# Attention times mixture of experts: probabilities times values dealt over two column halves of the TensorE array

**Profile.** How to read it: one execution, slowest core, us unless ns; L and a number is a source line. 1 busy time by engine, 2 the same in 40 slices (tenths; PEclk the granted TensorE clock), 3 DMA queues, 4 the chain that set the end, 5 groups by cost and what they waited for, 6 DMA issues and landing times.

```text
span 1773.9 us, 33037 instructions
## 1 busy us (share of the span) xinstructions
PE 1408.0 (79%) x7752; PEld 635.7 (36%) x7753; DVE 993.8 (56%) x2322; ACT 687.7 (39%) x1253; POOL 577.3 (33%) x733
## 2 busy tenths in 40 slices
PE   4488995788888888888688888888888888898566
PEld 2333331222222222222244444444444444444222
DVE  5499994666666665666444444444444434444387
ACT  2443202555455554645433333333333333333221
POOL 2443200000000000000146666666666656566400
PEclk9999996999999999999989999999999989999888
DMA  6272102554646556464687777777777767755676
GB/s 203 98 264 77 48 0 70 177 179 151 196 151 185 170 173 182 149 197 143 208 272 166 167 167 190 171 164 167 166 167 167 166 160 166 185 106 106 102 210 197
DMA packets 145035, 283.11 MB, mean 160 GB/s; under 512 B 17360, under 2 KB 75472, under 8 KB 136304
## 3 DMA queue, kind: packets, MB, share of 16 engines
q1 hardware_dynamic: 109168, 198.89, 35.1%
q0 software_dynamic: 35840, 83.91, 24.8%
HBM read 168.51 MB, written 114.03 MB: 159 GB/s over the span
## 4 chain that ended last, share of the span: by engine, by line
issue 28%; POOL 17%; PE 16%; DMA 15%; DVE 9%; SPq 8%; ACT 3%; POOLq 2%; DVEq 1%; ACTq 0%
PE bank L707 8%; DMA xT_all<-in_L_ffn_w_down_dram 6%; POOL y_sum L1474 6%; DMA y_sum<-scratch,idx_y 6%; POOL scratch L1459 5%; POOL idx L1456 4%; DVE o_all L1164 3%; PE bank L598 3%; PE bank L670 2%; ACT scratch L896 2%; POOL idx_y L1469 2%; SPq L458 1%; SPq L456 1%; SPq L443 1%; SPq L440 1%
## 5 line engine op out<-in xcount | busy, mean ns | idle before, releaser
L598 PE MATMUL bank<-xT_all,scratch 128*128 x2400 | 490.5, 348 | 11.1 <-DMA xT_all<-w_parts 10.7
L707 PE MATMUL bank<-scratch 128*33 128x512 f32 (+3 forms) x768 | 296.3, 495 | 64.1 <-ACT scratch L896 45.4
L1295 DVE TENSOR_SCALAR scratch<-bank,slot_w 128x512 f32<-128x512 f32 x160 | 120.0, 750 | 357.5 <-DMA y_sum<-scratch,idx_y 352.1
L1474 POOL DMA_INDIRECT y_sum<-scratch,idx_y x160 | 257.1, 1607 | 175.0 <-POOL idx_y L1469 116.3
L1208 DVE CUSTOM_DVE_ANT_0 scratch<-bank,scratch 128x1024 f32<-128x1024 f32 (+7 forms) x256 | 188.9, 755 | 179.0 <-PE bank L670 178.6
L598 PEld LDWEIGHTS bank<-xT_all,scratch 128*128 128x128 f16 x2400 | 230.3, 100 | 143.9 <-issue 28.3
L896 ACT ACTIVATE scratch<-bank,k_bias 128x1024 f32<-128x1024 f32 (+7 forms) x256 | 185.0, 735 | 213.2 <-PE bank L691 211.7
L1459 POOL DMA_INDIRECT scratch<-x_parts,idx x160 | 162.3, 1014 | 133.4 <-POOL idx L1456 121.1
L1446 POOL TENSOR_SCALAR_AFFINE_SELECT scratch<-scratch 128x1024 f32<-128x1024 f32 x16 | 16.7, 1042 | 566.6 <-ACT scratch L870 566.6
L946 ACT ACTIVATE scratch<-scratch 128x128 f16<-128x128 f32 x160 | 49.7, 311 | 381.4 <-DVE scratch L1276 381.4
L936 ACT ACTIVATE scratch<-bank 128x1024 f16<-128x1024 f16 x160 | 162.8, 1018 | 38.1 <-PE bank L748 35.5
(11 more groups left out here) (169 smaller groups left out, 1704.2 us busy)
## 6 DMA issues: line engine op xcount, KB each, us to landing
w_parts<-xT_all SPq DMA_DIRECT2D x32, 1280.0 KB, 5.8
xT_all<-w_parts SPq DMA_DIRECT2D x32, 1280.0 KB, 7.3
xT_all<-in_L_ffn_w_gate_dram SPq DMA_DIRECT2D x32, 384.0 KB, 6.5
xT_all<-in_L_ffn_w_up_dram SPq DMA_DIRECT2D x32, 384.0 KB, 7.1
y_sum<-scratch SPq DMA_DIRECT2D x4, 2176.0 KB, 16.5
qk_parts<-scratch SPq DMA_DIRECT2D x64, 128.0 KB, 1.8
xT_all<-in_L_ffn_w_down_dram SPq DMA_DIRECT2D x32, 256.0 KB, 6.8
xT_all<-in_L_ffn_w_down_dram SPq DMA_DIRECT2D x64, 128.0 KB, 5.6
```

The lines of the kernel that those rows point to most:

```text
L598: ins = pe.matmul(o, aT(i), b(j), start=first and k == 0, stop=last and k == 2, **kw)
L707: ins = pe.matmul(bank[0:HD + 1, 6 + half, a - half * 512:512], v_cur[l % 2][:, j, :], pr[j % 2][:, a - j * P:z - j * P], start=(j == 0), ...
L1295: dve.tensor_scalar(ysb[s], bank[:, 4 + s, :], slot_w[:, bass.ds(g2 * 2 + s, 1)], None, ALU.mult)\
L1474: pool.indirect_dma_start(y_sum[s], bass.IndirectOffsetOnAxis(ap=idx_y[s][:, :].bitcast(U32), axis=0), ysb[s], None, compute_op=ALU.add).t ...
```

**Starting point.**

- time, median of 3 runs: 1779.79 us (1779.57 to 1782.44)
- profiled execution, its span: 1773.9 us
- TensorE matmul busy, whole span: 1408.0 us (79%)
- VectorE / ScalarE / GpSimd busy: 993.8 / 687.7 / 577.3 us
- mean granted TensorE clock: 0.957

**Computes.**

```python
xn = _layernorm(x, axis=-1)
# attention, on xn
scores = jnp.einsum('bqhd,bkhd->bhqk', q, k) * scale
scores = jnp.where(causal[None, None], scores + bias[None], NEG)      # bias: slope of the head * (key - query)
attn = jax.nn.softmax(scores, axis=-1)
out = jnp.einsum('bhqk,bkhd->bqhd', attn, v).reshape(b, s, d)         # the change acts here
s = out @ out_w.T + out_b
# mixture of experts, on xn: out of 32 experts the 8 of largest router probability
h = silu(xn @ w_gate[e]) * (xn @ w_up[e]);   acc += h @ w_down[e] * w_e[:, None]
x = x + s * silu(acc)
```

**Modification.** Query block i of a pair now goes to column half i % 2 of the array: even blocks land on PSUM partitions 0 to 32, odd ones on 64 to 96, of one bank, at column (i // 2) * 128. Each key block j takes one matmul for either half (the last key block one only), whose moving operand is every second block of 128 queries. A pair's sums fill one bank instead of two, banks 6 and 7 alternate between pairs, and the first `values` of a pair waits for the copy of the pair before the last. The copy moves 97 partitions x 512 instead of 33 x 1024, and the sums and denominators go out in two DMAs each instead of one each. The last stage reads them in the order of the halves.

```diff
-    o_dram = nc.dram_tensor("o_sums", [D, T], F32, kind="Internal").ap()
-    den_dram = nc.dram_tensor("o_dens", [H, T], F32, kind="Internal").ap()
+    o_dram = nc.dram_tensor("o_sums", [D, 2, T // 2], F32, kind="Internal").ap()
+    den_dram = nc.dram_tensor("o_dens", [H, 2, T // 2], F32, kind="Internal").ap()
...
-            v, at = carve(at, [P, S]); o_sb.append(v)
+            v, at = carve(at, [P, S // 2]); o_sb.append(v)
...
+        COL = 64
+        def paired(g, q):
+            return g * 2 + (q % 2 * (NT // 2) + q // 2)
...
             def store_head(h, b):
-                tok = slice(b * S, (b + 1) * S)
-                sp.wait_ge(o_out, h * 2 + (b + 2))
-                sp.dma_start(o_dram[bass.ds(h * HD, HD), tok], o_sb[b][0:HD, :]).then_inc(o_st[b], 16)
-                sp.dma_start(den_dram[bass.ds(h, 1), tok], o_sb[b][HD:HD + 1, :]).then_inc(o_st[b], 16)
+                tok = slice(b * S // 2, (b + 1) * S // 2)
+                sp.wait_ge(o_out, h * 2 + (b + 3))
+                for r in range(2):
+                    at_ = r * COL
+                    sp.dma_start(o_dram[bass.ds(h * HD, HD), r, tok], o_sb[b][at_:at_ + HD, :]).then_inc(o_st[b], 16)
+                    sp.dma_start(den_dram[bass.ds(h, 1), r, tok], o_sb[b][at_ + HD:at_ + HD + 1, :])\
+                        .then_inc(o_st[b], 16)
...
                 if j == 0:
                     pe.wait_ge(v_ok, n + 1)
                     pe.wait_ge(o_out, n + 1)
-                for half in range(2):
-                    a, z = max(j * P, half * 512), (half + 1) * 512
-                    if a < z:
-                        ins = pe.matmul(bank[0:HD + 1, 6 + half, a - half * 512:512], v_cur[l % 2][:, j, :],
-                                        pr[j % 2][:, a - j * P:z - j * P], start=(j == 0),
-                                        stop=(j == 4 * half + 3))
+                for r in range(2):
+                    i = j + (j + r) % 2
+                    if i < QT:
+                        p_ = pr[j % 2].rearrange("p (k q) -> p k q", q=P)[:, i - j:QT - j:2, :]
+                        ins = pe.matmul(bank[r * COL:r * COL + HD + 1, 6 + l % 2, i // 2 * P:512], v_cur[l % 2][:, j, :],
+                                        p_, start=(j == 0), stop=(j == QT - 2 + r))
                 ins.then_inc(pv_done, 1)
...
-            dve.sem_inc(o_out, 1)
+            dve.sem_inc(o_out, 2)
...
             def take_output(n, h, b):
                 dve.wait_ge(pv_done, n * QT + (QT + 2))
-                dve.wait_ge(o_st[b], h * 32 + 32)
-                dve.tensor_copy(o_sb[b][0:HD + 1, :], bank[0:HD + 1, 6:8, :].rearrange("p a k -> p (a k)"))\
-                    .then_inc(o_out, 1)
+                dve.wait_ge(o_st[b], h * 64 + 64)
+                dve.tensor_copy(o_sb[b][0:COL + HD + 1, :], bank[0:COL + HD + 1, 6 + b, :]).then_inc(o_out, 1)
...
-                dve.tensor_tensor(on[s], o_T[:, :, bass.ds(t * P, P)], rb[q], ALU.mult).then_inc(on_ok, 1)
+                dve.tensor_tensor(on[s], o_T[:, :, bass.ds(paired(g, q) * P, P)], rb[q], ALU.mult).then_inc(on_ok, 1)
```

More of the change, by code:

```diff
@@ L384, in _ @@
                 sp.sem_inc(out_st[s], 16)
-                sp.sem_inc(o_st[s], 32)
+                sp.sem_inc(o_st[s], 64)
                 sp.sem_inc(x16_st[s], 16)
@@ L492, in _ @@
             for b in range(B):
[L493 to L498, removed]
+                sp.wait_ge(o_st[b], 64 * H + 64)
+            sp.dma_start(o_T, o_dram.rearrange("(c p) r t -> p c (r t)", p=P)).then_inc(ot_ld, 16)
+            sp.dma_start(rden[:, :], den_dram.rearrange("h r (a k) -> (h r a) k", k=NR)).then_inc(den_ld, 16)
+            sp.wait_ge(o_out, HEADS + 2)
             sp.wait_ge(w_st, E * 16 + 16)
@@ L526, in load_early @@
                 for k in range(P // HD):
-                    rows = rden_dram.rearrange("(c q) t -> q c t", c=C)[k:k + 1, :, bass.ds(t * P, P)]\
+                    rows = rden_dram.rearrange("(c q) t -> q c t", c=C)[k:k + 1, :, bass.ds(paired(g, q) * P, P)]\
                         .broadcast_to([HD, C, P])
@@ L737, in _ @@
             four_heads(H // 2 - 1, True)
-            pe.wait_ge(o_out, HEADS + 1)
+            pe.wait_ge(o_out, HEADS + 2)
             def turn_block(g4, q):
@@ L954, in step @@
                     hidden_hi(b + 2, s)
-            act.wait_ge(o_out, HEADS + 1)
+            act.wait_ge(o_out, HEADS + 2)
             take_block(0, 0)
```

**Outcome.** Change in run time: +0.89%.

| | before | after |
|---|---|---|
| time, median of 4 runs each | 1780.93 us (1779.57 to 1782.44) | 1796.53 us (1792.24 to 1800.12) |
| ratio to before, 95% interval | | 1.0089 (1.0067 to 1.0111) |
| span of the profiled execution | 1773.9 us | 1796.6 us |
| TensorE matmul busy | 1408.0 us | 1377.6 us |
| first to last start of the matmuls of `values` | 295.3 to 878.4 us | 296.6 to 898.8 us |

The kernel became slower by 0.9%, some 16 us, while TensorE did less. The added time lies in attention: from the first to the last matmul of `values` it is 583.1 us before and 602.2 us after, 19.1 us more.

The account below looks back on a forecast made before the run. The prediction took a ring through memory, 18.3 us per pair, to bound attention, so only key blocks 4 and 5 paid: 0.35 us per pair, 11 us in 32, 1780 - 11 = 1769 us, between 1756 and 1782 us.

Parts of the forecast that it names:

- a ring through memory: In attention, a repeating chain from weights landing through ScalarE, TensorE and SyncE to the next weights load, one turn per pair.
- the ring's turn: One turn of that attention chain, put at 18.3 us, beside a mean of 18.4 us per pair.
- buys nothing: In attention, shorter first key blocks and no copy wait help only pairs where TensorE is behind, nothing beyond the ring's turn.
- The gain by the overlap: In `values`, both array halves work at once; blocks 4 and 5 save 0.35 us per pair, 11 us in 32.
- the time of three: In `values`, four passes of half the columns take about three passes' time: block 4 from 1.05 to 0.8 us.
- the sum: The forecast total: 1780 us less 11 us, from 0.35 us per pair on key blocks 4 and 5, gives 1769 us.
- the prediction's likeliest case: For the whole kernel, partial overlap of the array halves in `values`: 11 us faster, 1769 us.
- its case of full overlap: In `values`, fully concurrent halves would save 0.7 us per pair, giving 1757 us.
- The wait for the copy of the sums: TensorE's wait in attention, 14.6 us of idle in 22 pairs, would go; on the path only where TensorE is behind.
- The two added stores and three added matmuls: Per attention pair: stores fall where SyncE is idle; 15 matmuls instead of 12 might cost time only on the slower side.
- The way to the slower side: In `values`, halves do not overlap and matmuls pay for starts or layout switches: 6 us, 1786 us; slower had chance 0.14.
- The 0.2 us more per pair: Added cost on the ring in attention from matmul starts or array layout switches, 6 us in all, giving 1786 us.

**Why the prediction was wrong.**

The forecast was 1769 us, 11 us faster; measured were 1796.5 us, some 16 us slower.

**The main cause.** The change made TensorE faster, and so made it idle before a wait that it does not control. In attention each pair of head and batch goes round a ring through memory: an expert's weights land, ScalarE splits them and only then takes the exponential of key block 4, TensorE does blocks 4 and 5 and the last transposed scores, SyncE issues, the next weights land. With both column halves at work TensorE was done with blocks 0 to 3 early: in the pair read from the traces they took 3.78 instead of 6.31 us, a wait of 0.67 us for the copy of the sums went too, and the idle ahead of block 4 grew from 0.34 to 3.43 us. Its granted clock fell from 1.00 to 0.50 there, and exactly the work behind the landing, which is on the ring, ran at half rate: 3.81 us instead of 2.87 us in that pair, whose turn grew from 18.3 to 19.3 us. In the stretch of 290 to 880 us the clock was 0.82 instead of 0.99, and attention took 19.1 us longer.

That the clock did it was shown by filling the idle: with ten unused matmuls put into it, and nothing else altered, the kernel took 1760.85 us at a clock of 0.96, 36 us less than without them. That the idle came of the change's faster matmuls was shown by taking the overlap away: with even and odd query blocks both sent to one column half the kernel took 1781.88 us at a clock of 0.99, the time of before. That kernel waits for the copy of the sums again too, so what of the idle is owed to the overlap and what to the copy is read from the traces (2.53 and 0.67 us) and not from a run.

**The step that failed** is the one that said that shorter first key blocks and a vanished wait for the copy, beyond the ring's turn "buys nothing". It was taken to cost nothing either. The prediction priced all work on the path at the clock of before (0.99) and never asked what the engine would do with the time it gained. It put TensorE's part of the turn 0.35 us shorter per pair; in the pair read it was 0.94 us longer. A warning was in the trace of the kernel before, in what TensorE waited for between 290 and 880 us (us in total, times, longest):

```profile
PE bank L707 <- ACT scratch L896: 45.4, 93, 2.6
```

TensorE already waited up to 2.6 us for an exponential, the clock still holding (1.00 from 856 to 861.2 us, around the wait that ended at 859.2), and blocks 0 to 3 ahead of that wait were the longest of those that the change shortens.

**That a ring through memory sets the pace** was right for the changed kernel and half right for the one before. There the landing of the weights is in the chain of waits in 18 of 32 pairs; in the others TensorE's own work is. The prediction took the mean per pair, 18.4 us, for a proof of the ring's turn of 18.3 us, but pairs paced by TensorE took about as long (17.5 to 18.4 us between the first `values` of one and of the next). With only SyncE's order altered, so that the weights are asked for before the heads, the kernel before took 1756.8 us and the changed one 1744.6 us.

**The gain by the overlap** was right in kind and put too low. The prediction expected float32's two passes to limit the overlap, so that four passes of half the columns take the time of three: block 4 from 1.05 to 0.80 us. That there are two passes, and that within a half they stay in order, the traces show. Before, the two records of key block 4 (1.05 us in all) begin at 601.2 and at 601.6 us:

```profile
L707 PE MATMUL bank<-scratch x2: 592/604/617, 601.2 to 601.6; 128*33 128x512 f32 x2
```

In the changed kernel the halves of key block 1 differ in size, so that their records can be told apart: one of either half begins at 603.6 us, and the second of either at 604.0 to 604.1 us (ns of one, least, median and most; first and last start in us; forms):

```profile
L716 PE MATMUL bank<-scratch x2: 511/564/617, 603.6 to 603.6; 128*33 128x384 f32 x1, 128*33 128x512 f32 x1
...
L716 PE MATMUL bank<-scratch x2: 486/539/592, 604.0 to 604.1; 128*33 128x384 f32 x1, 128*33 128x512 f32 x1
```

So the halves ran side by side pass by pass, and four passes took the time of two: in key block 0 four of 512 columns took 1.05 us, as long as two of 512 in key block 4 before. The time of three was the author's estimate, and no run shows it. With it the 0.35 us per pair of the sum falls: at a granted clock of 1.00 (with the idle filled) block 4 took 0.63 us, 0.42 us less than before, by itself more than the sum had for blocks 4 and 5 together. Block 0 took 1.05 us instead of 1.88, which is near the full overlap. With the idle filled by unused matmuls the kernel was 18.5 us faster than before; the prediction's likeliest case was 11 us, its case of full overlap some 22 us. For two tiles of 33 columns in float32 the gain was 1.88/1.05 = 1.8 times in key block 0; no run here has more than two tiles.

**The wait for the copy of the sums** went, as forecast. No run takes it back alone, so its worth in time stays open; in the changed kernel, where the landing paces all but one pair, it could only add to the idle.

**The two added stores and three added matmuls** cost nothing that could be measured: with them and without the overlap the ratio to before was 1.0005 (0.9989 to 1.0021), at most some 4 us. The way to the slower side that the prediction named, an array whose halves do not overlap and matmuls that each pay for a start, at 1786 us, did not happen; the kernel came out slower by another one. The 0.2 us more per pair that it set for them was the author's estimate; what a switch between the column halves costs was not measured by itself.

**What to carry to other kernels.**

Before you shorten an engine's work, find the wait that it will run into, and ask how long it will idle there and what it has to do right behind it: here TensorE's work behind 3.43 us of idle ran at a granted clock of 0.50, and one key block took 1.07 instead of 0.63 us. If such work lies on the path, either the wait has to be shortened first (here by asking for the weights before the heads: 52 us) or the idle kept filled (here ten unused matmuls: 36 us). Read the granted clock by stretches around the longest idle, not as one mean. And do not take a mean per turn for the turn of one ring: count in how many turns the ring's wait is really in the chain.

**What the runs showed of the hardware.**

- Two float32 matmuls into column halves 0 and 64 of the array ran side by side: with 512 columns each, two passes each, they took 1.05 us together (key block 0 of the changed kernel). That is what one such matmul took alone before, where the two of key block 0 took 1.88 us one after the other. The first passes of both halves of key block 1 began at 603.6 us, the second ones at 604.0 to 604.1 us; that the second pass of one half does not hold up the other half had not been expected.
- In one pair of the changed kernel the granted clock was 1.00 up to an idle of 3.43 us and 0.50 behind it, and the work on the path behind it took about 1 us more than before (3.81 against 2.87 us), although the two halves now ran side by side. With ten unused matmuls put into the idle, TensorE idled 0.94 us there and block 4 ran at the full rate, in 0.63 us.
- The copy of 97 partitions x 512 from PSUM took 0.69 us, that of 33 x 1024 took 1.21 us: with half the columns and three times the partitions it was shorter, so in these two the columns told.
